# Graph attention with residual and layer norm: the first four column tiles as plain fp32 products in half-row steps

### What does this kernel compute?

```python
Wh = X @ W.T
s_i = Wh @ r_src
s_j = Wh @ r_dst
e = s_i[:, None] + s_j[None, :]
e = jnp.where(e >= 0, e, ALPHA * e)
e = jnp.where(A == 0, -jnp.inf, e)
attention = jax.nn.softmax(e, axis=1)
output = attention @ Wh
return jax.nn.gelu(output, approximate=False)
...
x = _layernorm(x + _L0_gnn_ref(x, adj, L0_gnn_W, L0_gnn_r), axis=-1)
```

### Which lines change?

The first four column tiles are computed in eight steps of one tile and half of the rows (four tiles on the first 512 rows, then four on the other 512), with fp32 weights and fp32 scaled x straight into TensorE, without a split. Their adjacency comes in eight loads of half rows. Tiles 4 to 7 are loaded and computed one by one. The exponentials read the scores unclamped, and one clamp of all 64 columns is made ahead of the end. The row of exponentials is made by eight products whose stationary operand is one column broadcast to 128 columns and whose moving operand is the identity; VectorE reads the first tile's half row from PSUM, and ScalarE copies each half to SBUF. `r` is loaded on ScalarE's queue. The order on ScalarE and VectorE up to tile 8 is new.

```diff
-        self.LOADS = [(k, 1) for k in range(self.GT)] + [(k, 2) for k in range(self.GT, self.NK, 2)]
+        self.FULL = 2 * self.GT
+        self.LOADS = [(k, 1, h * self.HALF, self.HALF) for h in range(2) for k in range(self.GT)] + [
+            (k, 1, 0, rows) for k in range(self.GT, 2 * self.GT)] + [(k, 2, 0, rows) for k in range(2 * self.GT, self.NK, 2)]
...
-            sp.dma_start(m.r_in[:], r).then_inc(r_loaded, 16)
...
+            load_own(0)
             load_adj(0)
             load_adj(1)
+            load_own(1)
+            for i in range(2, len(LOADS)):
                 k = LOADS[i][0]
+                if i == TWO - 2:
+                    load_x(2)
+                if i == TWO:
+                    load_x(3)
...
             def factors(g):
-                act.wait_ge(s_cut, g + 1)
+                act.wait_ge(s_ready, GT * g + GT)
...
-            def row_diagonals(h):
-                act.wait_ge(R_own_ready, h + 1)
-                act.wait_ge(consts, 4)
-                for v in range(h * NV // 2, (h + 1) * NV // 2):
-                    nc.scalar.activation(R_diag[:, v, :], m.ident[:], ACT.Copy,
-                                         scale=R_own[:, v:v + 1]).then_inc(diag_ready, 1)
+            def row_half(h):
+                act.wait_ge(weighted, GT * h + 1)
+                nc.scalar.copy(R_row[:, bass.ts(h, HALF)], ps_row[h]).then_inc(row_ready, 1)
...
-            for h in range(2):
-                row_factors(h)
-                row_diagonals(h)
+            row_factors(0)
             gate(0)
             factors(0)
             scale_x(0)
-            high_x(0, 1)
-            act.wait_ge(row_product, 2)
-            nc.scalar.copy(R_row[:, HALF:], ps_row[1]).then_inc(row_ready, 1)
             gate(1)
-            for i in range(NS):
+            scale_x(1)
+            row_half(0)
+            gate(2)
+            scale_x(2)
+            row_factors(1)
+            gate(3)
+            scale_x(3)
+            gate(4)
+            row_half(1)
+            for i in range(GT + 1, FULL + 1):
+                gate(i)
+                if i == GT + 2:
+                    scaled_group(1)
+            for load in range(FULL + 1, gates_due(FULL - 1)):
+                gate(load)
+            for i in range(FULL, NS):
...
             def weigh(i):
+                if i == FULL:
+                    dve.wait_ge(multiplied, GT)
+                elif i == FULL + 2:
+                    dve.wait_ge(multiplied, FULL)
+                elif i >= TWO:
+                    dve.wait_ge(lo_ready, [2, 4][i - TWO] if i < TWO + PW else i - PW - FULL + 1)
+                if i in (0, GT):
+                    dve.wait_ge(row_product, i // GT + 1)
+                    row = ps_row[i // GT]
+                else:
+                    dve.wait_ge(row_ready, 1 if i < GT else 2)
+                    row = R_row[:, first:first + rows]
...
-            for h in range(2):
-                own_scores(h)
-                cut_own_scores(h)
+            own_scores(0)
             scores(0)
-            cut_scores(0)
-            dve.wait_ge(row_product, 1)
-            nc.vector.tensor_copy(R_row[:, 0:HALF], ps_row[0]).then_inc(row_first, 1)
-            for i in range(NS):
+            for i in range(3):
+                weigh(i)
+            own_scores(1)
+            weigh(3)
+            scores(1)
+            for i in range(GT, FULL):
+                weigh(i)
+            for i in range(FULL, NS):
...
+                if k in (2 * GT - 2, 2 * GT - 1):
+                    scores(2, range(2 * (k % 2), 2 * (k % 2) + 2))
+                elif g == 2:
+                    scores(3 + k % GT // 2)
+                elif g >= 3 and g + 2 < NG:
                     scores(g + 2, range(k % GT, k % GT + 2))
+            dve.wait_ge(s_ready, c.NK)
+            nc.vector.tensor_scalar(S_cut[:], m.S[:], S_MAX, -S_MAX, ALU.min, ALU.max).then_inc(s_cut, 1)
...
+            def spread_row(h):
+                pe.wait_ge(R_own_ready, h + 1)
+                for v in range(h * NV // 2, (h + 1) * NV // 2):
+                    last = nc.tensor.matmul(ps_row[h][:, bass.ts(v % (NV // 2), P)], R_own[:, v:v + 1].to_broadcast([P, P]),
+                                            m.ident[:], start=True, stop=True)
+                last.then_inc(row_product, 1)
+
+            def full_products(i):
+
+                k, _, first, rows = STEPS[i]
+                pe.wait_ge(weighted, i + 1)
+                pe.wait_ge(Vx_ready, k + 1)
+                for v in range(first // P, (first + rows) // P):
+                    last = nc.tensor.matmul(m.acc[:, v, 0:WC], weights_at(i)[:, v * P - first:v * P - first + P],
+                                            Vx[:, 0, k, :], start=(k == 0), stop=False)
+                last.then_inc(multiplied, 1)
+
+            pe.wait_ge(consts, 4)
+            spread_row(0)
...
+            for i in range(FULL):
+                if i == GT - 1:
+                    spread_row(1)
+                if i == GT:
+                    pe.wait_ge(row_ready, 2)
+                full_products(i)
```

More of the change, by code:

```diff
@@ L45, in __init__ @@
         self.NG = self.NK // self.GT
-        self.LOADS = [(k, 1) for k in range(self.GT)] + [(k, 2) for k in range(self.GT, self.NK, 2)]
+        self.FULL = 2 * self.GT
+        self.LOADS = [(k, 1, h * self.HALF, self.HALF) for h in range(2) for k in range(self.GT)] + [
+            (k, 1, 0, rows) for k in range(self.GT, 2 * self.GT)] + [(k, 2, 0, rows) for k in range(2 * self.GT, self.NK, 2)]
         self.LATE = self.NK - 2 * self.GT
-        self.STEPS = [(k, n, 0, rows) for k, n in self.LOADS if k < self.LATE] + [
+        self.STEPS = [load for load in self.LOADS if load[0] < self.LATE] + [
             (k, self.GT, h * self.HALF, self.HALF) for h in range(2) for k in (self.LATE, self.LATE + self.GT)]
@@ L63, in weighings, with gates_for, weighings_for @@
         return sum(step[1] for step in self.STEPS[:i + 1])
-    def load_of(self, k):
-        return (k, 0) if k < self.GT else (self.GT + (k - self.GT) // 2, k % 2)
+    def gates_for(self, k):
+        return 1 + max(i for i, load in enumerate(self.LOADS) if load[0] <= k < load[0] + load[1])
+    def weighings_for(self, k):
+        return k + 1 + self.GT
     def load_in_slot(self, i, slots):
         at = self.LOADS[i][0] % slots
-        return sum(1 for k, _ in self.LOADS[:i + 1] if k % slots == at)
+        return sum(1 for load in self.LOADS[self.GT:i + 1] if load[0] % slots == at)
 class Finish:
@@ L273, in fast_part @@
         adj_loaded = [sem(f"adj_loaded{i}") for i in range(ADJ)]
+        adj_half_loaded = [sem(f"adj_first_half_loaded{i}") for i in range(GT)]
         consts, ones_ready = sem("consts_ready"), sem("ones_ready")
-        row_first = sem("R_row_first_half_ready")
         src_product, dst_product = sem("wr_src_product"), sem("wr_dst_product")
         src_ready, dst_ready = sem("wr_src_ready"), sem("wr_dst_ready")
-        s_own_ready, s_own_cut, R_own_ready = sem("s_i_ready"), sem("s_i_cut"), sem("R_own_ready")
-        diag_ready, row_product, row_ready = sem("R_diag_ready"), sem("row_product"), sem("R_row_ready")
+        s_own_ready, R_own_ready = sem("s_i_ready"), sem("R_own_ready")
+        row_product, row_ready = sem("row_product"), sem("R_row_half_ready")
         s_ready, s_cut = sem("s_j_ready"), sem("s_j_cut")
@@ L291, in fast_part, with weights_at @@
         adj_g = adjT.rearrange("(g p t) i -> g p t i", p=P, t=GT)
-        def hi_count(k):
-            return k + 1 if k < GT else GT + k // GT
         def filled(i):
             return slice(0, STEPS[i][1] * STEPS[i][3])
+        def weights_at(i):
+            n = STEPS[i][1] * STEPS[i][3]
+            if i < FULL:
+                b, at = i // GT, i % GT * HALF
+            elif i < TWO:
+                b, at = (i - FULL) // 2, (i - FULL) % 2 * c.ROWS
+            else:
+                b, at = (i - TWO) % PW, 0
+            return weights[:, b, at:at + n]
         def x_tile(g, t):
@@ L313, in load_adj @@
             def load_adj(i):
-                k, n = LOADS[i]
+                k, n, first, rows = LOADS[i]
                 if k + n > ADJ:
-                    sp.wait_ge(gated, c.load_of(k + n - 1 - ADJ)[0] + 1)
+                    sp.wait_ge(gated, c.gates_for(k + n - 1 - ADJ))
                 at = k % ADJ
-                sp.dma_start(adj_in[:, at:at + n, :], adj_g[k // GT][:, k % GT:k % GT + n, :]).then_inc(
-                    adj_loaded[at], 16)
+                sp.dma_start(adj_in[:, at:at + n, first:first + rows],
+                             adj_g[k // GT][:, k % GT:k % GT + n, first:first + rows]).then_inc(
+                    adj_half_loaded[k] if i < GT else adj_loaded[at], 16)
             def load_x(g):
@@ L325, in load_x, with load_own @@
                 sp.dma_start(x_in[:, at], x_g[g]).then_inc(x_loaded[at], 16)
-            sp.dma_start(m.r_in[:], r).then_inc(r_loaded, 16)
-            for g in range(OWN):
```

(131 more changed lines are left out.)

53 lines of the change are left out of this document (17 added, 36 removed).

### Where does the old version spend its time?

How to read it: one execution, slowest core, us unless ns; L and a number is a source line. 1 busy time by engine, 2 the same in 40 slices (tenths; PEclk the granted TensorE clock), 3 DMA queues, 4 the chain that set the end, 5 groups by cost and what they waited for, 6 DMA issues and landing times.

```text
span 230.0 us, 4157 instructions; the slowest of 8 cores (227.8 to 230.0 us)
## 1 busy us (share of the span) xinstructions
PE 210.1 (91%) x1622; PEld 201.5 (88%) x1622; DVE 206.6 (90%) x340; ACT 182.8 (79%) x232; POOL 4.4 (2%) x15
## 2 busy tenths in 40 slices
PE   7755878999999999999999999999999999999930
PEld 7415768999999999999999999999999999999920
DVE  0749999999999999999999999999999999975581
ACT  2579999998979797979797979799999794654420
POOL 1000000000000000000000000000000000000230
PEclk9999999999999999999999999999999999999995
DMA  5999995969393939493939484899940000000211
GB/s 116 233 336 374 300 334 228 262 249 331 131 322 119 333 109 280 167 288 161 304 152 262 198 262 197 261 292 363 298 161 0 3 0 0 3 0 1 94 46 54
DMA packets 8936, 43.83 MB, mean 191 GB/s; under 512 B 1104, under 2 KB 2384, under 8 KB 5072
## 3 DMA queue, kind: packets, MB, share of 16 engines
q1 hardware_dynamic: 8768, 43.26, 57.7%
q10 hardware_dynamic: 144, 0.26, 0.3%
HBM read 42.47 MB, written 1.05 MB: 189 GB/s over the span
## 4 chain that ended last, share of the span: by engine, by line
PE 79%; DVE 11%; DMA 5%; ACT 1%; issue 1%; SPq 1%; DVEq 0%
PE acc L649 27%; PE acc L641 24%; PE acc L642 24%; DMA adj_in<-adjT 5%; DVE weights L531 3%; DVE P_lo L540 3%; PE acc L145 2%; DVE products L504 2%; PE acc L138 1%; DVE y L181 1%; DVE Vx_lo L546 1%; DVE stats L165 1%; DVE y L159 0%; ACT gates L371 0%; SPq L329 0%
## 5 line engine op out<-in xcount | busy, mean ns | idle before, releaser
L641 PE MATMUL acc<-Vx_hi,P_hi 128*128 128x258 f32 x512 | 125.2, 284 | 4.7 <-ACT P_hi L402 4.7
L642 PE MATMUL acc<-Vx_lo,P_hi 128*128 128x258 f32 x512 | 124.5, 282 | 0.0
L641 PEld LDWEIGHTS acc<-Vx_hi,P_hi 128*128 128x128 f32 x512 | 96.8, 189 | 5.9 <-issue 4.9
L642 PEld LDWEIGHTS acc<-Vx_lo,P_hi 128*128 128x128 f32 x512 | 96.7, 189 | 0.1
L531 DVE SCALAR_TENSOR_TENSOR weights<-R_row,X,gates 128x1024 f32<-128x1024 f32 (+1 forms) x71 | 80.0, 1189 | 0.4
L402 ACT CAST P_hi<-weights 128x2048 fp32r<-128x2048 f32 (+1 forms) x34 | 61.5, 1809 | 18.2 <-DVE weights L531 18.1
L540 DVE TENSOR_TENSOR P_lo<-weights,P_hi 128x2048 fp32r<-128x2048 f32 (+1 forms) x34 | 74.3, 2185 | 0.0
L649 PE MATMUL acc<-Vx_hi,P_lo 128*128 128x258 f32 x512 | 69.7, 287 | 2.9 <-DVE P_lo L540 2.8
L649 PEld LDWEIGHTS acc<-Vx_hi,P_lo 128*128 128x128 f32 x512 | 64.1, 189 | 5.8 <-DVE P_lo L540 5.4
L371 ACT ACTIVATE gates<-adj_in 128x2048 uint8<-128x2048 int32 (+1 forms) x34 | 61.2, 1807 | 1.5 <-DMA adj_in<-adjT 1.5
L386 ACT ACTIVATE Vx<-x_in,Vx 128x256 f32<-128x256 f32 x56 | 23.8, 498 | 0.0
(11 more groups left out here) (56 smaller groups left out, 69.2 us busy)
## 6 DMA issues: line engine op xcount, KB each, us to landing
adj_in<-adjT SPq DMA_DIRECT2D x30, 1024.0 KB, 10.3
x_in<-x SPq DMA_DIRECT2D x14, 512.0 KB, 5.0
adj_in<-adjT SPq DMA_DIRECT2D x4, 512.0 KB, 13.3
x_res<-x SPq DMA_DIRECT2D x2, 512.0 KB, 6.6
out<-y SPq DMA_DIRECT2D x8, 128.0 KB, 1.8
w_in<-W ACTq DMA_DIRECT2D x1, 256.0 KB, 3.2
wT_in<-WT SPq DMA_DIRECT2D x1, 256.0 KB, 12.6
r_in<-r SPq DMA_DIRECT2D x1, 2.0 KB, 3.0
```

What stands on the lines that cost most here:

```text
L641: nc.tensor.matmul(m.acc[:, v, 0:WC], weight, Vx_hi[:, g % WR, place, :], start=(k0 + t == 0), stop=False)
L642: nc.tensor.matmul(m.acc[:, v, 0:WC], weight, Vx_lo[:, g % WR, place, :], start=False, stop=False)
```

### What were the times without the change?

| what | value |
|---|---|
| time, median of 3 runs | 231.5 us (231.44 to 231.56) |
| profiled execution: its own time | 231.83 us |
| profiled execution: span of the slowest core | 230.0 us |
| TensorE busy | 210.1 us (91%), 1622 instructions |
| VectorE busy | 206.6 us (90%), 340 instructions |
| ScalarE busy | 182.8 us (79%), 232 instructions |
| chain that ended last | TensorE 79%, VectorE 11%, DMA 5% |
| mean granted TensorE clock, by core | 0.976 to 0.990 |

### What did the forecast say?

VectorE was taken to bind, TensorE following closely. Being 2.3 us ahead at tile 8, plus 0.9 from later clamps, less 0.1, gave 3.1 us, rounded up to 3.3: 228.2 us, range 225.7 to 230.8.

### Faster or slower?

The edit cost 2.0% of the run time.

The changed kernel takes 235.78 us in the median against 231.47 us for the kernel before, timed beside it: a ratio of 1.0197 with a 95% interval of 1.0179 to 1.0215. (The ratios of this document are estimated from runs taken side by side; they differ by up to 0.0013 from the quotient of the two medians, here 1.0186.) It is 4.3 us slower, where 3.3 us less had been forecast. The profiled execution took 235.82 us; its span on the slowest core is 234.0 us.

The account below looks back on a forecast made before the run.

Parts of the forecast that it names:

- The step that failed first: Start: TensorE's first product, at 18.37 us before, comes near 12 without diagonals, clamps and low parts.
- The risk that the prediction named: Half loads land late behind x loads, VectorE's new waits grow 5 us, TensorE starves: 233.5 us; chance of slower 0.09.
- VectorE's gain in the start: Up to tile 8: 7 us less work against some 8 us idle (3 before); tiles 8 and 9 near 37, VectorE 2.3 us ahead.
- VectorE binds, not TensorE: Steady part: a four-tile round takes VectorE about 11.8 us without idle; TensorE follows closely, so its 6 us earlier start does not count.
- The idle time on VectorE: Start: row copy, second row spread and eighth half-step's gate make some 8 us of idle against 3 before.
- the sum: Whole kernel: VectorE 2.3 us ahead, later clamps 0.9, less 0.1 for the single clamp: 3.1 us, rounded up to 3.3.
- Tiles 8 and 9 near 37: End of the start: VectorE weights tiles 8 and 9 near 37 us, not at 39.71.
- The wait behind the scaled group: Start: the eighth half-step's gate stands behind ScalarE's whole 3.2 us scaled group, named above all for the 8 us of idle.
- the later clamps: VectorE after the start: each clamp removed gives 0.07 us, 0.9 in all; the single 64-column clamp takes 0.1 back.
- its 7 us: VectorE's start loses four subtractions of about 1.1 us, four small ones of 0.35, a row copy of 0.7 and some clamps.
- From tile 8 on: At tile 8 one subtraction more is done (1.1 us), one score group fewer (1.4); later clamps then give 0.9, less 0.1.

Follow-up runs that it names:

- both changes in the order of the engine that feeds it: Kernel with r back, ScalarE reordered: eighth half-step's gate ahead of the scaled group, 231.65 us; or exponentials of tiles 8 to 11 ahead of a gate, 231.68 us.

### Why was the prediction wrong?

**The main cause.** The diff moves the load of r, 2 KB, from SyncE's queue, where it stood ahead of the x loads, to ScalarE's queue ahead of W, and the prediction did not price that line. With it r and W land late: TensorE's product of the two starts at 9.75 us and not at 4.10, and VectorE's first score at 12.32 and not at 7.13. The changed kernel took 235.78 us; with r back on SyncE's queue and nothing else altered it took 231.8 us; the old kernel with r moved alone took 236.81 us against 231.17. So this line costs about 4.0 us within the changed kernel and 5.6 us in the old one, and is nearly all of the loss. It is not all of the forecast's error: with r back, the 231.8 us still lie above the forecast of 228.2 us and its range up to 230.8.

**The step that failed first** is "without the diagonals, the clamps and the low parts I put it near 12", the start of TensorE's products. It took for granted that VectorE's first score stays at 7.1 us, where it waits for x: the moved load was a term put at nothing, without a reason. The measured start of the products is 18.30. With r back it is 12.97 on the slowest core and 10.9 to 11.6 on the others, near the forecast: the length of the chain behind the first score was about right, its beginning was not. The risk that the prediction named was late half loads of the adjacency, with 233.5 us; the load that was late was W.

**The second step that failed** is VectorE's gain in the start. Tiles 8 and 9 were to be weighted near 37 us and not at 39.71. With r back that weighting stands at 39.0 in the mean of the eight cores, against 38.4 in the old kernel: 0.6 us later, where 2.7 us earlier was forecast. This is most of the way from 3.3 us faster to 0.6 us slower.

**VectorE binds, not TensorE: right.** With r back, TensorE began tile 4 at 30.15 us, 4.6 us ahead of the old kernel (34.72), and the end did not come earlier: TensorE then waited 2.6 us at one stroke for P_lo, and its first product of the end stood at 207.44, against 206.94 in the old kernel. Taking the small clamps off VectorE in the old kernel, which leaves all of TensorE's work as it was, gave 2.0 us, 0.9 of them after the weighting of tiles 8 and 9.

**The idle time on VectorE: mechanism right, size too small.** The prediction had 8 us of idle in VectorE's start against 3 before. From VectorE's first score to the weighting of tiles 8 and 9 the kernel with r back takes 33.05 us on its slowest core, of which VectorE is busy 22.35, so it idles 10.7 us; the old kernel takes 32.58 us, busy 29.16, idle 3.4. The two stretches, by engine; the first line is the kernel with r back, columns are the stretch, its length, and busy time with the number of instructions for TensorE, its weight loads, VectorE, ScalarE and GpSimd, then clock, DMA share and GB/s:

```profile
7.26:40.31 33.05, 31.53 (x176) 27.23 (x175) 22.35 (x57) 23.59 (x38) 0.00 (x0) 1.00 0.98 304
```

and the old kernel:

```profile
7.13:39.71 32.58, 23.08 (x149) 18.94 (x149) 29.16 (x72) 29.15 (x49) 0.00 (x0) 1.00 0.95 305
```

Over the same steps of the program the change takes 6.8 us of busy time off VectorE and puts 7.3 us of idle time in. TensorE is busier by 8 us (31.53 against 23.08), and that buys nothing. Three of the added waits were not in the sum: one for an adjacency half load (1.1 us on VectorE behind ScalarE's 1.35 us for the load), one of 1.4 to 2.1 us before tile 8 for exponentials that ScalarE makes behind a gate, and one of 0.46 us before tile 12. "Tiles 8 and 9 near 37" became 38.2 to 40.3 on the eight cores with r back.

**The wait behind the scaled group was real, but the order of that gate does not matter.** For the idle time the prediction named above all the gate of the eighth half-step behind ScalarE's scaled group. With that gate put first, its 2.74 us of wait went and 3.03 us came at the next step, and the time stayed (231.65 against 231.8 us). What VectorE waits for is ScalarE's whole list between the second half of the row and tile 4, in both orders tried.

**The clamps: the later ones sized right.** The sum had 0.9 us for the later clamps less 0.1 at the end. Alone in the old kernel, all clamps together gave 2.0 us, with an interval of 1.4 to 3.2 (0.9863 and 0.9941 of 231.17), but this holds more than that term. In the means of the eight cores of the profiled executions, the stretch from tiles 8 and 9 to the end's first product is 0.9 us shorter, which is the term of the later clamps; the stretch from the first score to tiles 8 and 9 is 0.6 us shorter, and it holds the clamps of the start, which the prediction had among its 7 us; and the first score came 0.24 us earlier (6.86 against 7.10), which the clamps do not explain. The small rest is open.

**From tile 8 on** the prediction had 0.3 us of more work (one subtraction of 1.1 us done, one group of scores of 1.4 us still to do) and 0.8 us of gain by the clamps. With r back the stretch is shorter by 0.1 us only. An estimate from the rows: 0.9 us of gain, 0.3 us of work and the 0.46 us of wait before tile 12.

**The account.** Clamps off: 231.17 to 229.19. The fp32 steps, half loads, row spread and new order on top of that, with r in its old place: to 231.8, a loss of 2.6 us. r on ScalarE's queue: to 235.8, a loss of 4.0. This takes the clamps to be worth as much in the new kernel as in the old, which no run shows. The middle step is a difference of two kernels that differ in all these parts at once; which of them costs how much was not separated, and only the sum of VectorE's added waits, given above, speaks for the order of the start.

### What carries over to other kernels?

Before pricing what a change saves, follow the first chain of the kernel from its first load, and look at each load that moves between queues or places: moving a load of 2 KB cost 4.0 us here, because everything waits for it and for the load that shares its queue. Of the three orders timed here the fastest has the small inputs of the first product ahead of the bulk loads, one at the head of each of the two queues. And where one engine binds, count its idle time after the change and not the work taken off it: here 6.8 us less work came back as 7.3 us more waiting, and both changes in the order of the engine that feeds it only moved the wait.

### What did the runs show of the hardware?

The load of W, 256 KB, took 3.2 us from issue to landing on the slowest core (3.0 to 4.0 on all eight) when r alone was in the other queue until 1.19 us, 6.9 us (4.6 to 6.9) when the 512 KB load of x was issued at the same moment on the other queue and r stood behind W, and 8.4 us (7.2 to 8.6) when it stood behind r. The load of r, 2 KB, took 3.0 us (2.5 to 3.9) at the head of SyncE's queue, 5.3 us (3.7 to 6.6) at the head of ScalarE's queue beside the x load, and 9.1 us (7.8 to 9.1) behind W. So issuing on another engine's queue gave no way around the bulk loads, and with a head start of 0.45 us over them, one small load in each queue, both landed within 4.0 us of their issue on every core.

The Trainium skill, page "DMA: Bandwidth & Descriptors", section "Issuing engines are not separate DMA queues", says that loads started by different engines run on the same DMA engines and interleave. By that rule a load at the head of ScalarE's queue shares the DMA engines with the x load beside it, and the traces agree, with 3.2 against 6.9 us for W and 3.0 against 5.3 us for r. The same page, section "Queues, rings and completion order", says that a DMA engine takes turns between queues by whole packets, each of several descriptors. In the profile's page of the changed kernel ScalarE's queue (q10) has 288 packets, and in that of the kernel before 144: r, of 2 KB, adds as many as the 256 KB of W have. By that rule r would cost more turns against the bulk queue than its bytes suggest. The run with W ahead of r fits (r landed last, after 9.1 us), but no run here counts the turns, nor shows that the profile's packets are those of the rule, so this stays argued.

TensorE's passes for the product of W and r had a median of 634 ns in the changed kernel and the same, 634 ns, before, but the shortest were 634 and 379 ns: eight passes took 3.75 us after 5.82 us without work, and 3.24 us after 0.18 us without work. The granted clock is at full speed in both stretches. On another core of the same execution of the changed kernel (core 7) the passes of this product have a median of 631 ns, and there the granted clock is at half, the lower of its two levels (1.2 and 2.4 GHz). Columns as above; first core 2, then core 7:

```profile
9.70:12.00 2.30, 2.25 (x5) 1.85 (x6) 0.00 (x0) 0.16 (x1) 0.00 (x0) 1.00 1.06 230
...
9.70:12.00 2.30, 2.07 (x5) 1.73 (x6) 0.00 (x0) 0.00 (x0) 0.00 (x0) 0.50 1.04 206
```

So passes of the same length stand beside either record of the clock, and the record does not tell here which passes are slow. Which level core 2 had is not shown.
